# Layer norm with the statistics of all batches side by side, in seven stages of a three-layer-type transformer kernel

**Profile.** The page is one execution under the profiler, slowest core; times in us unless marked ns, Lnnn a source line. Parts: engine busy times, 40 slices in busy tenths (PEclk is TensorE's granted clock), DMA queues, the critical chain, the costliest instruction groups (busy, mean ns, idle before and its releaser), DMA issues. The chain is left out here.

```text
span 2858.8 us, 38901 instructions
## 1 busy us (share of the span) xinstructions
PE 1963.5 (69%) x13752; PEld 928.5 (32%) x13752; DVE 1740.2 (61%) x3232; ACT 1248.4 (44%) x2471; POOL 881.8 (31%) x1122
## 2 busy tenths in 40 slices
PE   0249999999998507884974068832199999558913
PEld 0222222222221505763543057721022222335613
DVE  2658999999993493123743921246877688354853
ACT  0115888888887003332641033321046567214720
POOL 0100000000000106881841068823065453123942
PEclk9779999999999558997985589966599899768956
DMA  4251222222210232330002023324012122000001
GB/s 135 89 142 29 65 58 50 66 58 53 70 50 24 62 90 34 57 40 19 2 2 59 1 34 56 41 78 144 1 38 72 47 72 65 20 1 1 3 0 30
DMA packets 136173, 139.80 MB, mean 49 GB/s; under 512 B 25296, under 2 KB 90960, under 8 KB 135984
## 3 DMA queue, kind: packets, MB, share of 16 engines
q1 hardware_dynamic: 107248, 118.04, 14.8%
q0 software_dynamic: 28736, 19.30, 5.0%
HBM read 69.01 MB, written 67.73 MB: 48 GB/s over the span
## 5 line engine op out<-in xcount | busy, mean ns | idle before, releaser
L631 DVE TENSOR_REDUCE aa_partial<-aa_psA 128x1 f32<-128x1024 f32 x512 | 601.7, 1218 | 70.3 <-PE aa_psA L563 70.3
L674 ACT ACTIVATE aa_e<-aa_psS 128x512 f32<-128x512 f32 x1024 | 553.7, 597 | 184.1 <-PE aa_psS L580 183.0
L580 PE MATMUL aa_psS<-aa_qt,aa_kt 98*128 98x512 bf16 x1024 | 315.8, 385 | 3.9 <-ACT aa_e L674 3.9
L593 PE MATMUL aa_psO<-aa_e,aa_vh 128*32 128x512 f32 x2048 | 273.6, 606 | 0.5 <-ACT aa_ot L680 0.4
L2350 DVE TENSOR_REDUCE ca_partial<-ca_psA 128x2 f32<-128x784 f32 x256 | 240.3, 970 | 49.5 <-PE ca_psA L2215 44.4
L2407 ACT ACTIVATE ca_e<-ca_psS 128x512 f32<-128x512 f32 x384 | 204.9, 599 | 87.9 <-PE ca_psS L2232 87.6
L2155 POOL DMA_INDIRECT ca_g<-c_records,ca_idxT x192 | 182.2, 949 | 147.9 <-DVE ca_idxT L2345 76.8
L536 POOL COPY aa_vh<-aw_vtok 128x144 f32<-128x144 f32 x32 | 10.1, 319 | 677.9 <-PE aa_psO L593 677.8
L561 PE MATMUL aa_psA<-aa_kt,aa_qt 48*128 48x512 bf16 x512 | 160.3, 386 | 5.5 <-DVE aa_partial L631 5.5
L563 PE MATMUL aa_psA<-aa_kb,aa_qb 48*128 48x512 bf16 x512 | 160.3, 386 | 0.0
L580 PEld LDWEIGHTS aa_psS<-aa_qt,aa_kt 98*128 98x128 bf16 x1024 | 61.9, 97 | 287.2 <-ACT aa_e L674 255.0
(11 more groups left out here) (502 smaller groups left out, 3935.2 us busy)
## 6 DMA issues: line engine op xcount, KB each, us to landing
aa_qt<-a_q_parts SPq DMA_DIRECT2D x32, 384.0 KB
a_sums<-aa_ot SPq DMA_DIRECT2D x32, 256.0 KB, 2.1
c_sums<-ca_ot SPq DMA_DIRECT2D x32, 256.0 KB, 2.0
c_records<-cq_rec SPq DMA_DIRECT2D x4, 1600.0 KB, 6.7
a_q_parts<-ar_part SPq DMA_DIRECT2D x24, 256.0 KB
a_q_parts<-aq_part SPq DMA_DIRECT2D x24, 256.0 KB, 3.2
a_k_parts<-aq_part SPq DMA_DIRECT2D x24, 256.0 KB, 3.4
aa_kt<-a_k_parts SPq DMA_DIRECT2D x64, 96.0 KB
```

What stands on the lines that cost most here:

```text
L580: pe.matmul(psS[:, n % 3, :], kt[0:FULL_ROWS, u, r, t * P:(t + 1) * P], qt[0:FULL_ROWS, u, r, q * 512:(q + 1) * 512], start=True, stop=Tru ...
L593: ins = pe.matmul(psO[at:at + 32, :], vh[:, p % 2, TILES * r + t, :], e[:, (n + 2 * r + q) % RING, :], start=(t == 0), stop=(t == TILES - 1))
L631: dve.tensor_reduce(partial[:, p % 2, m:m + 1], psA[:, use % 2, :], AX.X, ALU.max, negate=True).then_inc(a_taken, 1)
L674: act.activation(e[:, n % RING, :], psS[:, n % 3, :], ACT.Exp).then_inc(e_ready, 1)
```

**Starting point.**

| what | value |
|---|---|
| measured time, median of 3 | 2851.04 us |
| profiled execution, its own time | 2860.6 us |
| its span in the trace | 2858.8 us |
| TensorE (PE) busy | 1963.5 us, 69% |
| VectorE (DVE) busy | 1740.2 us, 61% |
| ScalarE (ACT) busy | 1248.4 us, 44% |
| GpSimd (POOL) busy | 881.8 us, 31% |
| mean granted TensorE clock | 0.836 of full speed |
| instruction transfers, queue q8 | 111 packets, 0.3% of 16 engines' span |

**Reference program.**

```python
def _layernorm(x, axis=-1, eps=1e-05):
    m = jnp.mean(x, axis=axis, keepdims=True)
    v = jnp.var(x, axis=axis, keepdims=True)
    return (x - m) / jnp.sqrt(v + eps)

x = x + attention(layernorm(x))            # a: softmax attention, a second layer norm inside; not touched
x = x + ffn(layernorm(x))                  # f1: router over 8 experts, top 257 tokens of each, gelu
x = x + retention(layernorm(x))            # b: q = x Wq + bq, k = x Wk + bk, v = x Wv + bv, decay mask, group norm
x = x + ffn(layernorm(x))                  # f2
x = x + kept_attention(layernorm(x))       # c: q, k, v = x W_attn; 391 kept keys per head
x = x + linear(layernorm(x))               # l1: x (W_int4 + A B) + bias
x = x + rwkv(layernorm(x))                 # r: xk = x + (shifted x - x) * maa_k, same for v, r, g; then Wr, Wk, Wv, Wg
x = x + linear(layernorm(x))               # l2
```

**Change tried.** The old class becomes NormTwice, which only the first block still uses. A new class Norm keeps the statistics of all four batches (mv, ve, rstd), so that taking statistics and scaling are separate steps; it has two PSUM buffers for the transposed batch (one in cq), and four buffers for the scaled batch in the routers. Each stage's loops are written out. In the routers the logits of all batches stay in PSUM and are copied once, and VectorE no longer waits for the stores of the scaled batches. In bi the biases of k and v are added as VectorE takes these products out of PSUM, in place of two additions over all batches in a step of their own. In ri the differences and the four mixed sources have two buffers each, and every source is announced by itself. In the linear stages the result has two PSUM buffers and is added to X after the next batches have been scaled.

```diff
...
+class Norm:
+
+    def __init__(self, st, env, pad=0, rings=2, turns=2):
+        self.env, self.pad, self.rings, self.turns = env, pad, rings, turns
...
+    def vector_stats(self, v, s):
+        xb = batch(self.env.X, s)
+        for j in range(TILES):
+            ins = v.bn_stats(self.stats[:, s % 2, j, :], xb[:, j, :])
+        ins.then_inc(self.stats_ready, 1)
+        v.wait_ge(self.stats_ready, s + 1)
+        for j in range(TILES):
+            ins = v.bn_aggr(self.mv[:, s, j, :], self.stats[:, s % 2, j, :])
+        ins.then_inc(self.var_ready, 1)
+
+    def gpsimd_rate(self, g, s):
+        g.wait_ge(self.var_ready, s + 1)
+        g.tensor_scalar(self.ve[:, s, :], self.mv[:, s, :, 1], LN_EPS, None, ALU.add).then_inc(self.ve_ready, 1)
+        g.wait_ge(self.ve_ready, s + 1)
+        g.tensor_tensor(self.rstd[:, s, :], self.ve[:, s, :], self.env.minus_half[:, 0:TILES],
+                        ALU.pow).then_inc(self.rstd_ready, 1)
+
+    def vector_scale(self, v, s):
+        v.wait_ge(self.var_ready, s + 1)
+        v.wait_ge(self.rstd_ready, s + 1)
+        if s >= self.rings:
+            v.wait_ge(self.t_ready, s - self.rings + 1)
+        xb = batch(self.env.X, s)
+        for j in range(TILES):
+            ins = v.tensor_scalar(self.y[:, s % self.rings, j, :], xb[:, j, :], self.mv[:, s, j, 0:1],
+                                  self.rstd[:, s, j:j + 1], ALU.subtract, ALU.mult)
+        ins.then_inc(self.y_ready, 1)
+
+    def tensor_turn(self, t, s):
+        t.wait_ge(self.y_ready, s + 1)
+        if s >= self.turns:
+            t.wait_ge(self.xt_ready, s - self.turns + 1)
+        for j in range(TILES):
+            ins = t.transpose(self.psT[:, s % self.turns, j * P:(j + 1) * P], self.y[:, s % self.rings, j, :], self.env.ident[:])
+        ins.then_inc(self.t_ready, 1)
+
+    def scalar_take(self, a, s):
+        a.wait_ge(self.t_ready, s + 1)
+        a.activation(self.xT[:, s % 2, self.pad:self.pad + T], self.psT[:, s % self.turns, :],
+                     ACT.Copy).then_inc(self.xt_ready, 1)
+
...
-            nm = Norm(st, env)
+            nm = Norm(st, env, rings=B)
             rw = st.sb("rw", [P, EXPERTS])
-            psR = st.ps("psR", [P, TILES, EXPERTS])
-            got, r_ready, r_taken = st.sem("got"), st.sem("r_ready"), st.sem("r_taken")
-            y_saved, y_stored = st.sem("y_saved"), st.sem("y_stored")
+            psR = st.ps("psR", [P, B, TILES, EXPERTS])
+            got, r_ready, y_stored = st.sem("got"), st.sem("r_ready"), st.sem("y_stored")
...
-
-                    def body(s, u):
-                        wait_alone(sp, nm.y_ready, s + 1)
-                        sp.dma_start(normed.rearrange("(b j p) d -> b p j d", b=B, p=P)[ds(s, 1)].rearrange(
-                            "o p j d -> (o p) j d"), nm.y[:, u]).then_inc(y_stored, 16)
-                        sp.wait_ge(y_stored, s * 16 + 16)
-                        sp.sem_inc(y_saved, 1)
-                    loop_batches(sp, body)
+                    for s in range(B):
+                        sp.wait_ge(nm.y_ready, s + 1)
+                        sp.dma_start(tokens(normed, s), nm.y[:, s]).then_inc(y_stored, 16)
+                    sp.wait_ge(y_stored, 16 * B)
                     sp.wait_ge(saved_total, 16 * B)
 
                 @block.vector
                 def _(dve):
-                    nm.credits(dve)
-                    dve.sem_inc(y_saved, 2)
-
-                    def body(s, u):
-                        dve.wait_ge(r_ready, s + 1)
-                        dve.tensor_copy(logits[:, :, ds(s, 1), :].rearrange("p j b e -> p j (b e)"),
-                                        psR[:]).then_inc(r_taken, 1)
-                    loop_ahead(dve, lambda s, u: nm.vector(dve, s, u, saved=y_saved), body)
+                    for s in range(3):
+                        nm.vector_stats(dve, s)
+                    nm.vector_scale(dve, 0)
+                    nm.vector_stats(dve, 3)
+                    for s in range(1, B):
+                        nm.vector_scale(dve, s)
+                    dve.wait_ge(r_ready, B)
+                    dve.tensor_copy(logits[:].rearrange("p j b e -> p b j e"), psR[:])
...
-def retention_inputs(nc, env, st, weights, jobs, mixes=None, pad=0):
...
+def retention_inputs(nc, env, st, W, cols, bk, bv, QK, KT, V):
...
     with nc.Block() as block:
         @block.vector
         def _(dve):
-            nm.credits(dve)
-            ch = Chain(dve, own)
-            if mixes is not None:
-                dve.memset(nm.xT[:, :, 0:pad], 0.0).then_inc(src_ready, 1)
-
-            def body(s, u):
-                if mixes is not None:
-                    dve.wait_ge(nm.xt_ready, s + 1)
-                    x = nm.xT[:, u, pad:pad + T]
-                    ch.start(s)
-                    ch(dve.tensor_tensor(diff[:], nm.xT[:, u, 0:T], x, ALU.subtract))
-
-                    dve.wait_ge(p_ready, s * J)
-                    for m in range(n_src):
-                        ins = dve.scalar_tensor_tensor(src[:, m, :], diff[:], mixes[:, m:m + 1], x, ALU.mult, ALU.add)
-                    ins.then_inc(src_ready, 1)
-                    dve.wait_ge(src_ready, s + 2)
-                    dve.sem_inc(nm.xt_free, 1)
-            loop_ahead(dve, lambda s, u: nm.vector(dve, s, u), body)
+            def by_tokens(s):
+                for n, (dst, bias) in enumerate(((KT, bk), (V, bv))):
+                    dve.wait_ge(p_ready, JOBS * s + 3 + n)
+                    dve.tensor_tensor(tiles(dst, s), out(n), bias[:].unsqueeze(1).broadcast_to([P, TILES, D]),
+                                      ALU.add).then_inc(tokens_taken, 1)
+
+            for s in range(3):
+                nm.vector_stats(dve, s)
+            nm.vector_scale(dve, 0)
+            nm.vector_stats(dve, 3)
+            nm.vector_scale(dve, 1)
+            nm.vector_scale(dve, 2)
+            by_tokens(0)
+            nm.vector_scale(dve, 3)
+            for s in range(1, B):
+                by_tokens(s)
 
...
-            retention_inputs(nc, env, st, None, [
-                (0, W["Wq"][:], "channels", cols[:, 0:1], None, lambda s: tiles(QK, s)[:, :, 0, :]),
-                (0, W["Wk"][:], "channels", cols[:, 1:2], None, lambda s: tiles(QK, s)[:, :, 1, :]),
-                (0, W["Wk"][:], "tokens", None, ACT.Copy, lambda s: tiles(KT, s)),
-                (0, W["Wv"][:], "tokens", None, ACT.Copy, lambda s: tiles(V, s)),
-            ])
-            bias_done = st.sem("bias_done")
-            with nc.Block() as block:
-                @block.vector
-                def _(dve):
-                    for x, bias in ((KT, bk), (V, bv)):
-                        dve.tensor_tensor(x[:], x[:], bias[:].unsqueeze(1).broadcast_to([P, B * TILES, D]),
-                                          ALU.add).then_inc(bias_done, 1)
-                    dve.wait_ge(bias_done, 2)
+            retention_inputs(nc, env, st, W, cols, bk, bv, QK, KT, V)
...
+def rwkv_inputs(nc, env, st, W, mixes, QK, KT, V, G):
...
+            def mix(s):
+                x = nm.xT[:, s % 2, 1:1 + T]
+                dve.wait_ge(nm.xt_ready, s + 1)
+                dve.tensor_tensor(diff[:, s % 2, :], nm.xT[:, s % 2, 0:T], x, ALU.subtract).then_inc(diff_ready, 1)
+                dve.wait_ge(diff_ready, s + 1)
+                if s >= 2:
+                    dve.wait_ge(p_ready, JOBS * (s - 1))
+                for m in range(SOURCES):
+                    dve.scalar_tensor_tensor(src[:, s % 2, m, :], diff[:, s % 2, :], mixes[:, m:m + 1], x, ALU.mult,
+                                             ALU.add).then_inc(src_ready, 1)
+
+            dve.memset(nm.xT[:, :, 0:1], 0.0).then_inc(padded, 1)
+            dve.wait_ge(padded, 1)
+            nm.vector_stats(dve, 0)
+            nm.vector_stats(dve, 1)
+            nm.vector_scale(dve, 0)
+            nm.vector_stats(dve, 2)
+            nm.vector_scale(dve, 1)
+            mix(0)
+            nm.vector_stats(dve, 3)
+            nm.vector_scale(dve, 2)
+            mix(1)
+            nm.vector_scale(dve, 3)
+            mix(2)
+            mix(3)
+
...
+            def jobs(s):
+                for n, (m, w) in enumerate(((0, W["WrT"]), (1, W["WkT"]), (1, W["WkT"]), (2, W["WvT"]), (3, W["WgT"]))):
+                    x, c = src[:, s % 2, m, :], JOBS * s + n
+                    pe.wait_ge(src_ready, SOURCES * s + m + 1)
+                    if c >= 2:
+                        pe.wait_ge(p_taken, c - 1)
+                    if n < 2:
                         for k in range(2):
-                            ins = pe.matmul(o[:, k * 512:(k + 1) * 512], w, x[:, k * 512:(k + 1) * 512], start=True, stop=True)
+                            ins = pe.matmul(psP[:, c % 2, k * 512:(k + 1) * 512], w[:], x[:, k * 512:(k + 1) * 512],
+                                            start=True, stop=True)
                     else:
                         for k in range(TILES):
```

(153 more changed lines are left out.)

96 lines of the change are left out of this document (52 added, 44 removed).

**Forecast.** A chain of waits, no full engine, was taken to bound the linear stages and routers. Savings of 40 + 36 + 25 + 11 + 8 = 120 us, all on the path, gave 2731 us, between 2708 and 2758.

**Effect.** The kernel now needs 4.3% less time.

The kernel after takes 2727.79 us, the median of four runs (2726.49 to 2732.67), where the kernel before takes 2851.47 us (2850.29 to 2853.43, four runs): a ratio of 0.9569 with a 95% interval of 0.9552 to 0.9585, 123.7 us less. The profiled execution took 2732.67 us.

What follows compares the result with a forecast made beforehand.

Steps and rivals of the forecast that it cites:

- sum of 120 us: All seven stages: savings of 40, 36, 25, 11 and 8 us add up, all on the path.
- Linear stages: l1 and l2: other batches' statistics and scalings fill VectorE's waits; 28 to 29 us instead of 49, 20 us saved each.
- Routers: f1r and f2r: same chain, some 47 us, falls to 29, limited by TensorE and the stores; 36 us for both.
- ri: Two source sets spare VectorE 4.0 us of waiting; about 10.5 us a batch, 57 us in place of 83, 25 saved.
- the credit given to the second set alone: In ri, VectorE's 4.0 us wait for TensorE to finish with the only source set goes; 25 us saved.
- bi: TensorE already continuous; only the bias step goes, eight batch-wide additions of 1.22 us and a meeting of engines, 11 us.
- cq: Two batches lose statistics, aggregation and the wait for GpSimd, 4.4 us each, from an otherwise unchanged chain: 8 us.
- The strongest way to slower: Written-out loops starve engines of instructions, some 20 us in each of seven stages, about 2870 us; slower had chance 0.01.

**Why the prediction was right, and where a term of it was not.**

The main cause of the 123.7 us is that engines stopped waiting for each other in the seven stages, which together went from 447.8 to 327.4 us, 120.4 less. VectorE did no less work: its busy time went from 1740.2 to 1741.5 us. Written-out loops are not the cause: with the loops alone written out, the seven stages became 4.2 us shorter. The prediction saw this, and its sum of 120 us is the sum that the stages show. That the two agree to 0.4 us is luck: three terms were 8.5 us too small together (the two linear stages and ri) and three 8.0 us too large (the two routers and bi).

**Linear stages, predicted 20 us each, measured 22.3 and 21.5.** The step was that VectorE would need four times its 5.6 us a batch and 6 us to fill and drain, 28 to 29 us from the first statistics to the last addition. It was 27.8 and 27.5 us. Both halves of the new order are needed, and in l1 about equally: with the statistics taken batch by batch again (and GpSimd's bias addition kept out of the way) the stage took 37.3 us instead of 29.1, with the result added right behind its own product 39.9, and in the old order, with single PSUM buffers, 50.2 with its loops written out. The two losses, 8.2 and 10.8 us, nearly make up the 21.1; both kernels are free of the contention with GpSimd described below, which costs the kernel after some 2 us. The second PSUM buffers were not taken away alone.

**Routers, predicted 18 us each, measured 15.1.** The prediction named TensorE and the stores as the limit and didn't put TensorE's time in. After the change VectorE ends its scalings at 965 us and then waits 14.62 us for TensorE, which is busy for 18.62 of the 19 us to 980 us, at a granted clock of 0.50 of full speed (1.2 GHz): 1.95 us for a batch's transposes and 3.42 for its products of eight columns. The first transposition starts 8.9 us into the stage and four batches take TensorE 21.5 us more, so the 29 us that the prediction reckoned with could not hold; the stage takes 33.7 us. With only the statistics in turn again it took 36.9, with only the logits copied batch by batch 38.2, and with the whole old order and its buffers, loops written out, 48.0: here each part alone costs little, and both together, with the old buffers, 14.3. VectorE's rows before show its idle time ahead of the scalings, 2.2 us each, ended by GpSimd's power and none by a store, so the stores are not what was gained.

**ri, predicted 25 us, measured 29.7; the step that doesn't hold is the credit given to the second set alone.** The prediction gave the gain to the second set of sources, which spares VectorE its 4 us of waiting, and nothing to the single announcements; its own lengths, 83 and 57 us, make 26 and not 25. With one set put back and every source still announced by itself, ri took 58.0 us instead of 54.8: on top of the announcements the second set is worth 3.2 us. With one set and TensorE waiting for all four sources, it took 80.2, so with one set it is worth 22.2 us that TensorE starts on the first source while VectorE mixes the second. A batch then comes every 10.5 us even with one set, since TensorE waits 0.6 us (1.45 before the last batch) instead of 4.2, and the products behind the wait run faster. Over the products TensorE's granted clock was 0.79 before, 0.80 with one set awaited together, 0.96 with one set announced one by one, and 0.95 after. The prediction left the clock out: the first two products of a batch took 3.78 and about 3.0 us before, and 1.88 us each in the later batches after. Its 10.5 us a batch of VectorE didn't set the pace either: after the change the first products of the last three batches start 9.7 and 8.8 us apart, which is TensorE's own work for a batch.

Two sets with all four sources awaited together weren't tried. An estimate from the rows of the kernel after gives some 58 us for it: TensorE would start the first batch some 3.6 us later, behind its mixing of 4.87 us, and each later mixing would end before TensorE comes to it. If that holds, either measure alone ends the two engines' waiting for each other, and the 22 us belong to whichever comes first; the prediction's second set was then enough for nearly all of the gain, though not the only way to it. The order of the norm is worth 6 us in ri (61.0 and 61.1 us with statistics in turn).

On such gaps the Trainium skill, "TensorE: Matmul & The Clock Gate", section "HAM oscillation — how this bites in real kernels", describes a matmul kernel whose groups of products are parted by waits for a transfer, so that each group starts with TensorE cold, and advises restructuring the loop so that TensorE stays warm. Here the wait is for VectorE, and the trace agrees: behind a wait of 4.16 us the same product took 3.78 us, without it 1.88.

**bi, predicted 11 us, measured 8.8.** The bias step cost more than its additions: with it put back, 10.7 us pass between the end of the last copy from PSUM and the next stage's first VectorE row, two additions of 4.42 us and the meetings, against 1.3 us after. That is 9.4, and the stage took 58.4 us instead of 49.4. The prediction over-sized an addition as four batches at 1.22 us, 4.88 where 4.42 is measured. It also took for given that TensorE is as continuous as before; but its granted clock over the products was 0.93, and 0.97 before, as the clock rose later in them: the first two products took 3.62 and 2.34 us, and 2.71 and 1.88 before. In two other kernels with the same code for bi (those with other changes undone in the linear stages and routers, or in ri alone) these two took 2.77 and 1.88, and 2.45 and 1.88, and bi took 48.1 and 47.7 us, 10.1 and 10.5 less than before. So up to 1.7 of the 2.2 us that were missing come from when the clock rose, and not from the term.

**cq, predicted 8 us, measured 7.9.** The step was that two batches lose the statistics and the wait for GpSimd, 4.4 us each. The rows agree: ahead of the third batch's scaling 4.4 us passed before (statistics from 1903.77 us, scaling at 1908.20), and after the change that scaling follows directly on the last result. With the same code cq took between 86.1 and 87.8 us in four kernels. With statistics in turn again it took 99.0 us, longer than the 95.7 of the kernel before. Of that excess 1.4 us are a batch of scalings that took 3.52 us instead of 2.14 beside a copy on GpSimd; the rest wasn't isolated.

**The strongest way to slower, 20 us of missing instructions in each stage, did not occur.** The instruction queue moved the same 111 packets before and after, and the loops written out alone made the kernel some 9 us faster, not slower, of which only 4.2 us are in these stages.

The 3.3 us between the 120.4 of the stages and the medians' difference can't be placed: the attention stages behind cq, whose code isn't touched, took 506.5 us in the profiled execution before and 496.0 after, and 494.7 to 510.8 in the other kernels without regard to what was changed.

**What to carry to other kernels.**

Where no engine is full, write down VectorE's list of operations in order and look at which engine each one waits for: put work of other batches into those waits, and look at the consumer's side too, since a consumer that starts on the first of several pieces gained 22 us here where the pieces had one set of buffers, and a second set only 3 on top of it. The second set without it wasn't run; an estimate has it gain about as much, so try the cheaper of the two first. Undo the parts of such a change one at a time and in pairs, since two orders can add up (8.2 and 10.8 of 22 us in a linear stage) or hide each other (3.2 and 4.5 of 15 in a router). When a chain is taken away, put the time of the next engine into the sum, at the clock that its rows show: in the routers that was TensorE at half its clock.

**What the runs showed of the hardware.**

**GpSimd's addition blocks VectorE's scaling.** A scaling of 128x128 float32 from SBUF to SBUF takes 0.34 us. When it meets GpSimd's addition of the bias to X (2.36 us) it took up to 2.38 us, as if it waited for the addition to end. In the kernel after this lengthens 16 scalings to 6.26 us where 4.3 would do. With each batch's statistics taken right ahead of its scaling and the addition left late, a batch of scalings took 4.09 us instead of 2.14; with the additions then moved behind the scaling of their own batch, no scaling of the linear stages took over 0.346 us, and these stages became 5.2 and 7.1 us shorter. In cq, in both of these kernels, a scaling beside a copy on GpSimd took up to 1.08 us, against 0.344 us at most in the kernel after. The statistics beside the same addition kept their time: 1.64 us at 2700.18 us in l2, with the addition from 2700.35 us. This is the row:

```profile
2700.35 2.36 POOL L2679 TENSOR_TENSOR main_X<-main_X,main_lin_b 128x1024 f32<-128x1024 f32 x1
```

The Trainium skill, "SBUF — State Buffer", section "Who interferes with whom", says that tensor_scalar can enter a mode that also takes the pair of ports that VectorE shares with GpSimd, and that whichever engine issues first then holds the pair for its whole instruction while the other fully blocks. The 2.38 us beside an addition of 2.36 to 2.39 us agree. Each linear stage after the change still pays about 2 us for it on VectorE; whether moving the additions in the kernel after would shorten the stage wasn't tried.

**TensorE stayed at half its clock while it was busy.** In the routers it worked for 18.62 of 19 us, on transposes and on products with eight columns, and the granted clock was 0.50 throughout, the lower of its two levels (1.2 GHz). It had stood idle for 11.6 us before the first transposition. In ri, busy for 39.01 of 41 us with products of 128 and 512 columns, it was 0.95. The Trainium skill, "TensorE: Matmul & The Clock Gate", section "What's actually happening", says that the clock is held back by default and that activity releases it. The routers' rows show a stretch where an engine that the profile calls 98% busy was not released; why isn't shown.
